# First-layer attention by row tiles of a two-layer decoder kernel

## The edit

The first layer's attention is cut into 12 units of 512 score columns: four heads of the first tile each (4 units), then two heads of the second tile each (8 units). One maximum over 512 columns serves a unit. Scores use two banks. Transposes follow one step after the scores, value products two steps after. The first tile's output product, context product, second norm and quantised product are spread over steps 5 to 12 of the loop; its third norm stands on VectorE between pieces of the second tile's chain. The rotary embedding of the second tile comes after the first tile's keys and queries have been transposed. The float8 quantisation of the last weight moves from the first layer's loop to the second layer's. Filler matmuls ("keep_warm") are fewer, and the one ahead of the loop is gone. The second tile's half of x is a transfer of its own.

```diff
-WARM = {"loads": 8, "rope": 7, "rows": 1, "quant": 15, "ffn": 15, "end": 15, "float8": 10}
+WARM = {"loads": 8, "rope": 7, "rows": 1, "quant": 13, "ffn": 8, "end": 15, "float8": 10}
...
+QUADS = H // 4
+UNITS0 = QUADS + PAIRS
+QK_STEP = {2: 0, 3: 1, 4: 2, 6: 3}
+STEPS0 = UNITS0 + 2
-AT0 = {"energy": 1, "ctx_max": 2, "ctx_exp": 3, "silu": 4, "ctx_norm": 4, "ctx_T": 5, "weights": 6, "ssm_x": 8, "ssm_dt": 9,
-       "soft_in": 10, "soft_abs": 11, "softplus": 12, "float8": 7}
+AT0 = {"energy": 1, "ctx_max": 1, "ctx_exp": 2, "ctx_norm": 3, "scales": 3, "ctx_T": 4, "silu": 5, "weights": 6,
+       "norm": 5, "attn_T": 6, "attn_out": 7, "r1_T": 8, "ctx_out": 9, "quant": 10, "tern": 10, "ssm_x": 10, "xq_T": 11, "ffn": 12, "ssm_dt": 12}
+FLOAT8 = 10
+def unit(u):
+    return (0, range(4 * u, 4 * u + 4)) if u < QUADS else (1, range(2 * (u - QUADS), 2 * (u - QUADS) + 2))
...
@@ loads
-                load(f"qk_{k}", xT[:, k, :], dram["xT"][k * P:(k + 1) * P, :])
+                load(f"qk_{k}", xT[:, k, 0:P], dram["xT"][k * P:(k + 1) * P, 0:P])
                 load(f"qk_{k}", w_qk0[:, k, :], dram["w_qk0"][k * P:(k + 1) * P, :])
             load("early", early[:, :], dram["early"])
+            load("x_rest", xT[:, :, P:T], dram["xT"].rearrange("(k p) t -> p k t", p=P)[:, :, P:T])
...
@@ TensorE
-            def scores_a(h):
+            def scores_a(u):
+                t, heads = unit(u)
+                bk, width = sc[u % 2], (t + 1) * P
...
+                for i, h in enumerate(heads):
+                    p, dst = h // 2, bk.ap[:, i * width:(i + 1) * width]
                     mm(dst, qT0[:, p, h % 2, t * P:(t + 1) * P], kT0[:, p, 0:t + 1, :], True, False)
                     ins = mm(dst[:, t * P:(t + 1) * P], ident_h[:, :], causal[:, :], False, True)
...
-            keep_warm("rope")
-            pe.wait_ge(split0, 2 * TT)
-            for p in range(3):
-                qk_transposes(p)
-            for s in range(H + LAG_V):
-                if s < H:
+            for s in range(STEPS0):
+                if s < UNITS0:
                     scores_a(s)
-                if 0 <= s - LAG_T < H:
-                    probs_T_a(s - LAG_T)
-                if 0 <= s - LAG_V < H:
-                    values_a(s - LAG_V)
+                if s == AT0["ctx_out"]:
+                    rows_add(0, "r1_T", "ctx_out", r1T, xattnT)
+                if 0 <= s - 1 < UNITS0:
+                    probs_T_a(s - 1)
+                if 0 <= s - 2:
+                    values_a(s - 2)
+                if s == AT0["r1_T"]:
+                    r1_rows_T(0)
...
+                if s == AT0["attn_T"]:
+                    rows_first(0)
+                    attn_rows_T(0)
+                if s == AT0["attn_out"]:
+                    attn_out_a(0)
+                if s == AT0["tern"]:
+                    tern_rows()
...
+                if s == AT0["xq_T"]:
+                    xq_rows_T(0)
+                if s == AT0["ffn"]:
+                    ffn_a(0)
...
+            rows_first(1)
+            attn_rows_T(1)
+            attn_out_a(1)
+            r1_rows_T(1)
+            keep_warm("rows")
+            rows_add(1, "r1_T", "ctx_out", r1T, xattnT)
+            x3_rows_T(0)
             keep_warm("quant")
-            chain_T("xq_T", xq0, xq0_ready)
+            xq_rows_T(1)
+            ffn_a(1)
             keep_warm("ffn")
-            chain_T("x3_T", x3, x3_ready)
+            x3_rows_T(1)
...
@@ ScalarE, behind the loop over the units
+            softplus_exp()
+            softplus_ln()
+            root_of_variance("norm_3_0", 1, 0)
+            first_tile("x3_T", x3T)
+            rows_2(1)
             decays(0)
...
             decays(1)
+            root_of_variance("norm_3_1", 1, 1)
             decays(2)
-            root_of_variance("norm_3")
-            first_tile("x3_T", x3T)
...
@@ VectorE
-            for t in range(TT):
-                rope_0(t)
+            rope_0(0)
+            rope_sum(0)
             low_0(0)
-            low_0(1)
...
-            qkT_drain(1)
-            for s in range(H + LAG_T):
-                if s < H:
+            qkT_drain(0, 0)
+            qkT_drain(0, 1)
+            rope_0(1)
+            for s in range(STEPS0):
+                if s < UNITS0:
                     max_a(s)
+                if s == 0:
+                    rope_sum(1)
+                    qkT_drain(0, 3)
+                    own_time()
+                if s == 1:
+                    low_0(1)
...
-                if s == AT0["float8"]:
-                    float8_scales()
-                if 0 <= s - AT0["float8"] < 7:
-                    float8_weights(s - AT0["float8"], s - AT0["float8"] + 1)
+                if s == AT0["norm"]:
+                    attn_norm_a(0)
+                if s == AT0["attn_out"] + 1:
+                    stats_1(0)
+                if s == AT0["ctx_out"]:
+                    stats_2(0)
+                if s == AT0["quant"]:
+                    quant_0(0)
...
-            attn_norm_a()
+            attn_norm_a(1)
             second_tile("attn_T", attn0T)
+            residual_3(0)
             drain(row_bank[1], "attn_out", r1[:, 1, :], row_bank[1].ap[:, 0:D])
             second_tile("r1_T", r1T)
-            stats_1()
-            stats_2()
-            quant_0()
-            with_bias(0)
+            norm_3(0)
+            stats_1(1)
+            stats_2(1)
+            quant_0(1)
+            with_bias(1)
             second_tile("xq_T", xq0T)
-            with_bias(1)
-            residual_3()
-            row_root("norm_3", tiles_of(resid), meanwhile=centre_3)
+            residual_3(1)
+            norm_3(1)
             second_tile("x3_T", x3T)
...
@@ VectorE, in the loop over the second layer's heads
+                if s == FLOAT8:
+                    float8_scales()
+                if 0 <= s - FLOAT8 < 7:
+                    float8_weights(s - FLOAT8, s - FLOAT8 + 1)
...
@@ GpSimd
             conv_0()
+            ternary()
             silu_u()
-            ternary()
```

More of the change, by code:

```diff
@@ L250, in decoder_kernel @@
         over = sb("over", [P, 3])
-        heads0 = [[f"head{h}" for h in range(H) if h % 3 == r] for r in range(3)]
+        units = [[f"unit{u}" for u in range(UNITS0) if u % 2 == r] for r in range(2)]
         heads1 = [[f"b_head{h}" for h in range(H) if h % 2 == r] for r in range(2)]
-        work = [bank("work0", ["ctx_qk", "energy", "ctx_T", "ssm_x", "ssm_dt", "attn_out", "ctx_out",
-                               "ffn", ("q0", 2)] + [f"q{p}" for p in range(2, PAIRS)] + [f"out{h}" for h in OUT_APART] + ["ffn_c"]),
-                bank("work1", [("attn_1", 0), "q1"])]
@@ L259, in decoder_kernel @@
[L259 to L262, removed]
+        work = [bank("work0", ["ctx_qk", "energy", "ctx_T", "attn_T", "r1_T", "ssm_x", "xq_T", "ssm_dt", "x3_T",
+                               ("q0", 2)] + [f"q{p}" for p in range(2, PAIRS)] + [f"out{h}" for h in OUT_APART] + ["ffn_c"]),
+                bank("work1", ["attn_1", "q1"])]
@@ L265, in decoder_kernel @@
                    + [f"b_head{h}" for h in range(1, H, 2)] + ["xq_T_c"])]
-        ov = bank("ov", ["v", ("attn_0", 0), "gamma", "k0", "k1"] + [f"out{h}" for h in range(H) if h not in OUT_APART])
-        row_bank = [work[0], sc[0]]
+        ov = bank("ov", ["v", "attn_0", "attn_out", "ctx_out", "ffn", "k0", "k1"] + [f"out{h}" for h in range(H) if h not in OUT_APART])
+        row_bank = [ov, sc[0]]
+        rowT_bank = [work[0], tp[1]]
+        attn_bank = [(ov, "attn_0"), (work[1], "attn_1")]
@@ L415, in ctx_T @@
                 wait_free(work[0], "ctx_T")
-                transposes(work[0].ap, tiles_T(xattn), ident).then_inc(work[0].full, 1)
+                transposes(work[0].ap, blocks_T(xattn), ident).then_inc(work[0].full, 1)
             def ssm_x():
@@ L453, in qk_transposes @@
+                for n in range(KD):
+                    ins = mm(sc[2].ap[:, D + n * P:D + (n + 1) * P], ones[:, :], gdiag[:, n, :], True, True)
+                ins.then_inc(sc[2].full, 1)
+            def qk_transposes(t, j):
+                bk, job = qkT_bank[t][j], f"qkT{t}_{j}"
+                pe.wait_ge(split0, 2 * t + 2)
+                wait_free(bk, job)
                 blocks = [qk_split[:, t, c, 2 * p:2 * p + 2, :, :].rearrange("p h s d -> p (h s d)")
-                          for c in range(2) for t in range(TT)]
+                          for p in (2 * j, 2 * j + 1) for c in range(2)]
@@ L455, in qk_transposes @@
                 transposes(bk.ap, blocks, ident).then_inc(bk.full, 1)
[L457 to L461 removed]
+            def scores_a(u):
+                t, heads = unit(u)
+                bk, width = sc[u % 2], (t + 1) * P
+                j = heads[0] // 4
+                pe.wait_ge(qkT_bank[t][j].free, qkT_bank[t][j].after(f"qkT{t}_{j}"))
+                if u == 0:
@@ L470, in scores_a, with probs_T_a, values_a @@
                 ins.then_inc(bk.full, 1)
[L472 to L481, removed]
+            def probs_T_a(u):
```

(114 more changed lines are left out.)

407 lines of the change are left out of this document (190 added, 217 removed).

## What the kernel has to compute

```python
x = layernorm(x + L0_attn(x))          # 16 heads of 16, rotary, causal softmax, output product
x = layernorm(x + L0_xattn(x, ctx))    # softmax(query(ctx) @ key(ctx).T) applied to x's features
x = layernorm(x + L0_ffn(x))           # ternary weights, rows quantised to +-127, scale, bias
x = layernorm(x + L1_attn(x))          # 16 heads of 128, 4 kv heads, rotary, windowed mask
x = layernorm(x + L1_xattn(ctx, x))    # selective scan over ctx, gated by silu(x)
x = layernorm(x + L1_ffn(x))           # float8 product

def L0_attn(x, Wqkv, WO):
    q, k, v = split_heads(x @ Wqkv.T)                  # each (B, 16, 256, 16)
    q, k = rotary(q), rotary(k)
    scores = q @ k.T / sqrt(16) + triu(-inf, k=1)      # row t sees keys 0..t only
    return (softmax(scores) @ v).merged() @ WO.T

def L0_ffn(x, weight, bias):
    xn = x / sqrt(mean(x * x, -1) + 1e-8)
    gamma = mean(abs(weight), -1)
    w = clip(round(weight / (gamma + 1e-8)), -1, 1)
    s = max(abs(xn), -1) / 127
    xq = clip(round(xn / (s + 1e-8)), -127, 127)
    return (xq @ w.T) * gamma * s + bias
```

## Where the time went without the edit

| what | value |
|---|---|
| time, median of 3 runs | 172.17 us (171.85 to 176.77) |
| the profiled execution's own time | 171.82 us |
| span of its slowest core | 170.0 us |
| PE, weight loads, DVE, ACT, POOL busy | 154.8, 117.5, 122.5, 92.9, 80.7 us |
| chain that ended last, by engine | PE 62%, DVE 27%, ACT 3%, DMA 3% |
| mean granted TensorE clock, the 8 cores | 0.880 to 0.991 |

### Profiler output for the unedited kernel

The page is one execution under the profiler, slowest core; times in us unless marked ns, Lnnn a source line. Parts: engine busy times, 40 slices in busy tenths (PEclk is TensorE's granted clock), DMA queues, the critical chain, the costliest instruction groups (busy, mean ns, idle before and its releaser), DMA issues.

```text
span 170.0 us, 2417 instructions; the slowest of 8 cores (163.1 to 170.0 us)
## 1 busy us (share of the span) xinstructions
PE 154.8 (91%) x774; PEld 117.5 (69%) x777; DVE 122.5 (72%) x292; ACT 92.9 (55%) x260; POOL 80.7 (47%) x74
## 2 busy tenths in 40 slices
PE   6898879999999798899999999999999999999940
PEld 2275759899977346665888888888888888784410
DVE  4098978989546997869679977797696755107693
ACT  3028959758715855045466363667949488811401
POOL 6913994493994003900001947499988360600000
PEclk9999999999999999988888888888888888888885
DMA  6888989920176740000000000000000000000000
GB/s 94 262 208 222 261 298 327 337 78 4 27 124 218 271 104 0 0 0 2 4 0 0 0 0 0 0 4 4 0 0 0 0 0 0 4 0 0 0 2 31
DMA packets 9548, 12.26 MB, mean 72 GB/s; under 512 B 1048, under 2 KB 7872, under 8 KB 9280
## 3 DMA queue, kind: packets, MB, share of 16 engines
q1 hardware_dynamic: 9392, 11.98, 24.7%
q10 hardware_dynamic: 144, 0.13, 0.2%
HBM read 11.95 MB, written 0.16 MB: 71 GB/s over the span
## 4 chain that ended last, share of the span: by engine, by line
PE 62%; DVE 27%; ACT 3%; DMA 3%; issue 2%; SPq 1%; DVEq 0%
PE sc L360 27%; PE work L360 13%; PE ov L360 11%; PE tp L364 7%; DMA first<-in_w_qk 3%; PE tp L360 3%; DVE neg_max L1057 2%; DVE wide L1044 2%; DVE stats L995 1%; DVE wide L1264 1%; DVE qk_rot L1034 1%; DVE rope_b L1372 1%; DVE inner L1257 1%; DVE turn L1027 1%; DVE turn L1022 1%
## 5 line engine op out<-in xcount | busy, mean ns | idle before, releaser
L1610 POOL TENSOR_TENSOR drive<-drive,wide 128x512 f32<-128x512 f32 x8 | 10.2, 1274 | 34.5 <-DVE drive L1123 34.5
L856 ACT ACTIVATE probs<-sc,neg_max 128x256 f32<-128x256 f32 x32 | 14.9, 470 | 19.3 <-DVE neg_max L1394 19.3
L360 PE MATMUL sc<-second,first 128*128 128x256 f32 x64 | 21.9, 455 | 0.6 <-DVE first L1377 0.6
L360 PE MATMUL sc<-w_o,inner 128*128 128x256 f32 x64 | 19.5, 437 | 0.0
L1603 POOL TENSOR_TENSOR drive<-du,wide 128x1024 f32<-128x1024 f32 x8 | 18.8, 2362 | 0.5
L1394 DVE TENSOR_REDUCE neg_max<-sc 128x2 f32<-128x512 f32 x16 | 11.0, 685 | 10.2 <-PE sc L360 10.2
L360 PE MATMUL work<-x3T,w_q 128*128 128x256 f32 x64 | 17.3, 423 | 0.0
L360 PE MATMUL ov<-first,v 128*128 128x256 f32 x56 | 17.1, 436 | 0.0
L360 PEld LDWEIGHTS sc<-second,first 128*128 128x128 f32 x64 | 12.6, 223 | 5.2 <-issue 2.5
L360 PEld LDWEIGHTS work<-x3T,w_q 128*128 128x128 f32 x64 | 13.7, 214 | 2.3
L728 ACT ACTIVATE probs<-probs,inv 128x256 f32<-128x256 f32 x32 | 14.4, 502 | 0.0
(11 more groups left out here) (260 smaller groups left out, 342.2 us busy)
## 6 DMA issues: line engine op xcount, KB each, us to landing
w_q<-in_w_q SPq DMA_DIRECT2D x1, 2048.0 KB, 13.9
w_o<-in_w_o SPq DMA_DIRECT2D x1, 2048.0 KB, 18.7
wide<-rows_scratch SPq DMA_DIRECT2D x4, 512.0 KB, 10.9
wide<-rows_scratch SPq DMA_DIRECT2D x4, 256.0 KB, 11.0
first<-in_w_qk SPq DMA_DIRECT2D x2, 256.0 KB, 4.6
w_f<-in_w_f SPq DMA_DIRECT2D x2, 256.0 KB, 7.3
w_k<-in_w_k SPq DMA_DIRECT2D x1, 512.0 KB, 9.3
w_v<-in_w_v SPq DMA_DIRECT2D x1, 512.0 KB, 13.1
```

The costliest lines, as they stand in the source:

```text
L360: return pe.matmul(out_, lhsT, rhs, start=first, stop=last)
L856: ins = nc.scalar.activation(probs1[:, h % 3, t, :], bk.ap[:, t * T:(t + 1) * T], ACT.Exp, bias=neg_max1[:, h, t:t + 1], accum_out=sums1[: ...
L1610: g.tensor_tensor(st, st, c_rep[:, k, :, :], ALU.mult).then_inc(pool_step, 1)
```

## A guess before measuring

Loads then VectorE bound the start, VectorE then TensorE the loop, a serial chain with VectorE mostly busy the tail. Loop end 2.7 plus tail 3 gave 5.7 us, 4.7 kept: 172.2 to 167.5 us, range 163.6 to 171.8.

## Measured

The kernel now needs 4.4% more time.

The kernel with the change took 179.55 us (median of 4 runs, 177.60 to 180.77). The kernel before, run beside it, took 171.85 to 177.09; the ratio is 1.044 (95% interval 1.039 to 1.048).

A forecast was written before the change was run, and what follows sets the result against it.

The forecast's parts named there:

- First scores 3.4 us earlier: Start: first scores need one tile only, so second-tile rotary (2.55 us) and two splits (0.86) leave the way, to 14.3.
- The loop at 29.5 us: Loop over heads: 28 us from VectorE's work plus 1.5 of in-order stalls, ending near 43.8 instead of 46.5, gain 2.7.
- The route to the other side: Loop: unit cycle 3 us instead of 2.3, quantisation holding back maxima; loop 38 us, time 176; slower by over 2%: 0.10.
- The tail shorter by 3 us: Serial 19.5 us tail: one tile less removes about 5.5 us, first tile's residual and third norm give 2.5 back.
- One us for two score banks and the float8 work: Deduction of 1 us from the gain: transposes waiting for exponentials with two score banks, float8 work under second layer's heads.

## Looking back

### Why the prediction was wrong

A core's time falls into four parts: up to its first scores; the loop, up to the norm of the second tile's values; the tail, up to the product with the third norm's roots; and the second layer behind it.

**The main cause: the loop over units is 7.2 us longer at full clock.** It takes 37.57 us where the loop over heads took 30.33, on every core that kept a granted clock of 1.00 (three cores of the changed kernel, all eight once filler products, which multiply zeros and are read by nothing, were added). The path pays it in full: 2.9 us won at the start, 7.2 lost here. TensorE is busy 28.70 of 30.33 us in the old loop and 33.64 of 37.57 in the new one, with the same number of head products in both. It was already the engine with the least idle time, and the first tile's output, context and quantised products, its transposes and the weight's transposes all came into this stretch. Taking the first tile's chain out of the loop brought it to 34.6 us, so 2.9 of the 7.2 are the chain. Of the other 4.3, TensorE's busy time in that run gives 1.8 as further work and 2.5 as idle time; that these add up to the loop's length is read from the trace and was not shown by a run. Some of those are plain: 1.1 us for the first exponentials, 1.1 us for the context's first result, 1.0 us for the weight's scales, 0.7 us near the end. The longer way out of the last unit is another: from the start of its scores to the second tile's norm 7.0 us pass, before 4.5 (6.2 with the first tile's chain out). How much each is worth stays open: with two of the waits moved to other steps they came back elsewhere, and the loop took 38.2 us at full clock.

**The second cause: the clock fell where TensorE's waits gather.** Behind the waits of 1.1 us at the loop's start, three cores fell to the lower of the two levels, 1.2 GHz, between 20 and 26 us, and the loop took 40.70 us there. A group of four products took 2.07 us on such a core and 1.13 on one at full clock. The prediction had no term for the thinner fill. Eleven filler products around that place brought all eight loops to 37.57; with fillers in the tail as well the kernel went from 1.0% slower than the one before to 0.3% faster on the same chip (176.8 us), where the kernel before was itself at a mean clock near 0.82. The slowest core's span was 179.0 and 177.1 us in two profiles without these fillers and 174.7 with them. So 3.1 us of the slowest core's loop are the clock's, and 1.1 of its tail (17.97 against 16.82). In the kernel before, on the same chip, a thinner fill alone cost 1.1 us. The Trainium skill, "TensorE: Matmul & The Clock Gate", section "What's actually happening", says that the array's clock has two levels and that TensorE's activity decides between them; this trace agrees, with 0.56 granted in the stretch with the waits and 1.00 once they were filled. Beside these two levels the traces show a granted clock of 0.81 over most of the second layer.

**First scores 3.4 us earlier.** Nearly right: 2.9 us from slowest core to slowest core, 2.8 in the mean of the eight, by the second tile's rotary work and two splits that left the way.

**The loop at 29.5 us: the step that failed.** The prediction took the loop's length from VectorE's budget, 28 us plus 1.5 of stalls; to the later mark used here that is 31.0. The budget was about right (VectorE was busy 28.7 us) and it was the wrong engine. TensorE, at 13.69 of the last 13.7 us of the old loop, had no room for a chain beneath it, and the prediction counted none of the products that the change moves in. The old loop's 28.7 us of work and 1.6 of idle time with the 4.9 us that came in make 35.2 us, most of the way to 37.57. The route to the other side, "the loop then lasts 38 us, and the time is 176", gave the right length, with a unit's cycle of scores, maximum, exponentials and transposes at 3 us instead of 2.3. Units did follow each other at 2.8 us in the mean (1.8 to 4.6, core 7), but the cycle by itself does not need that: with the first tile's chain out, four units in a row followed at 1.8 to 2.2 us. How much of the rest is the quantisation that holds back the maxima was not shown.

**The tail shorter by 3 us.** At full clock it went from 17.39 to 16.82 us, 0.6 and not 3. The later loop pushed GpSimd's sums of the softplus from under the loop into the tail; with them put behind the tail it took 15.22 us, 1.6 less, and two operations of VectorE on 2 columns took 0.15 us each instead of 0.66 and 0.65. That leaves 2.2 us of the forecast 3. So the direction held, and the term was mis-sized mostly by what a neighbour engine did, which the prediction did not ask for. It also means, by estimate from these two tails, that the chain beneath the loop did not pay: 2.9 us of loop for about 2.2 of tail. With the chain put back behind the loop the tail took 20.9 us, 4.1 more, but 3.5 of these are VectorE's operations beside GpSimd's, as the same joined chains took 17.39 us in the kernel before. The Trainium skill, "SBUF — State Buffer", section "Who interferes with whom", has a port pair that VectorE and GpSimd share under an exclusive lock; the 0.66 us beside a GpSimd operation that ends 0.02 us earlier agrees with it.

**One us for two score banks and the float8 work.** At a granted clock of 0.81 everything behind the third norm took 105.1 us in the filled kernel against 104.6 before, so 0.5. At full clock it is more: 97.8 us in the kernel before (cores 0 and 1) and 99.8 to 100.0 us in two variants of the changed one, about 2 us.

**The sum.** From the slowest core before (170.0 us) to the one with the fill (174.7): start -2.4, loop +7.2, tail -0.6, second layer +0.5. The changed kernel as it is adds the lower clock on top, 3.1 in the loop and 1.1 in the tail, and comes to 179.0 (its start 0.5 earlier and its second layer 0.4 longer cancel).

### What to carry to other kernels

Before work is laid beneath a loop, add up for each in-order engine what it will then have to do in that stretch, the engine with the least idle time first: here TensorE had 1.6 us of idle time in 30.3 and was given 4.9 us of work. Price a chain that is moved beneath a loop on both sides with the same neighbours: here it cost 2.9 us of loop and spared an estimated 2.2 us of tail, and the 4.1 us that a direct comparison gave held 3.5 us of another engine's work beside VectorE. Work that a longer loop pushes back lands on the chain behind it. When fill products go, look at the first steps of the new order, where an engine waits for the first result of a pipeline that is not yet full, and look at every core: three of eight showed the loss and three did not.

### What the runs showed of the hardware

The same program with the same waits had a granted clock of 0.50 at 20 to 26 us on three cores, 0.72 on two and 1.00 on three; in a second profile of it five cores had 1.00. So a place of this kind costs up to 3.1 us on some cores and nothing on others, and one core's trace alone would have missed it.

The level of 0.81 began at different places. In the kernel before it began near 70 us, and on cores 0 and 1 not at all. With less fill it began at 12 to 15 us on all cores, in the changed kernel at 75 to 79 us. In the run with GpSimd's sums later it did not come on cores 4 to 7, and in the one with two waits moved on no core. What chooses among these stays open; from the third norm to the end it decides between 97.8 and 104.6 us in the kernel before, as much as most changes to it.

Small operations of VectorE grew fourfold, 0.15 to 0.66 us, beside a GpSimd operation on 256 columns, and one on 4 columns from 0.17 to 1.12 us beside GpSimd operations on 512, in a chain where each waits for the one before.
